# Four message-passing layers on one core: columns of three edge stages taken one chunk ahead, attention rows turned by ScalarE, wide one-hots, five columns in the first stage

## The chip, the core and the metric

The kernel runs on one core of a Trainium2 chip. The metric is the device time of one execution in microseconds. The core has TensorE (PE), VectorE (DVE), ScalarE (ACT), GpSimd (POOL) and SyncE (SP), each with its own queue of instructions, worked in order; the engines meet only at semaphores.

## What is computed

A graph of 12500 nodes with 32 features and 212500 directed edges, sorted by destination, goes through four layers. Each gathers rows of source nodes, forms a message per edge, sums the messages of each destination and normalises:

```python
x = _layernorm(x + _L0_gnn_ref(x, L0_gnn_W, src, dst), axis=-1)
x = _layernorm(x + _L1_gnn_ref(x, ..., src, dst), axis=-1)
x = _layernorm(x + _L2_gnn_ref(x, L2_gnn_W, L2_gnn_b, src, dst), axis=-1)
x = _layernorm(x + _L3_gnn_ref(x, edge_index, edge_attr_4, edge_attr_8, 12500, ...), axis=-1)
```

Layer 0 is `segment_sum(X[src], dst) @ W`. Layer 1 is graph attention with four heads and a GRU cell: softmax weights per destination over `leaky_relu(el[src] + er[dst])`, and `segment_sum(feat[src] * alpha, dst)`. Layer 2 is layer 0 with degree norms, where the degrees are counts of `src` and `dst`. Layer 3 is a tensor product with weights from a small radial network.

## The kernel before

The stages run one after the other with a barrier between them: edge stage, border stage (joins the partitions' sums), node stage, four times. This change touches the first three edge stages: `edge_stage_plain` for layers 0 ("e0", the first stage) and 2 (the third stage), and `edge_stage_attention` for layer 1 (the second).

**Tiling.** Each of the 128 partitions owns 1664 edges in a row, in 52 chunks of J = 32. All tiles by chunk have two buffers, b = 0 and 1, and the loops run over 26 pairs of chunks (i, b). For a chunk, 26 of the 32 rows per partition come by indirect DMA, issued by GpSimd one column of 128 rows at a time (L325, L1108). The other k = 6 columns come by TensorE, class `Columns`: VectorE makes one-hot picks out of a row of keys (`make_picks`, L276, ten instructions of 125 x 768), TensorE multiplies them with the node table held in SBUF as three bf16 parts (`product`, L294, 30 matmuls a column, into one PSUM bank), and VectorE takes the column with a mask (`take`, L308) and sums it into the row buffer (`put`, L312). `used` semaphores free the banks: six banks in the first stage, three in the second, four in the third. Then VectorE scans the chunk along its edges (L347, or L1230 in the second stage), and the sums are stored.

**Order around the change.** VectorE's order is written out by hand. In the first and third stage an iteration is: picks for the next chunk, wait for this chunk's row buffer, mask, take and put this chunk's columns, wait for the gathers, scan, and tell SyncE, which stores (L524); the landing of the store frees the buffer for GpSimd. TensorE makes the columns of the same chunk. In the first stage VectorE also makes one-hots of the edges' source and destination digits, 32 edges in four groups of OH = 8 (L624 and L625, 32 narrow compares a group), and TensorE counts them up (L680), to get the degrees; its order is six columns, then the four groups. There are two one-hot buffers, so the third group waits for the matmuls of the first. In the third stage TensorE, between columns, runs the two radial layers (L375, L367), and ScalarE their Silu (L408, L394) and the stores and loads of that network.

**Second stage.** Here an iteration is: scans of `er` (L1188), takes and puts of the six columns, wait for the gathers, logits and running maximum (L1200 to L1212), then `expo_ready`; picks for the next chunk; then ScalarE's exponentials `wexp` and `rowexp`; four multiplies of the gathered rows by the weights (L1219, which reads `gat` with the feature axis outside, so with a stride of 40 elements), after which `gat_free` lets GpSimd gather again; four long scans (L1230) with weight tiles `wide`, which ScalarE makes (L1156) into two PSUM buffers. ScalarE then turns the result (L1160 to L1162) and stores it.

Of the kernel before, what the change touches and what calls it, by code (L numbers as in the profile page):

```python
# [26 lines left out]
BF16 = mybir.dt.bfloat16  # L27
# [38 lines left out]
K0 = 6  # L66
# [291 lines left out]
def radial_tensor(nc, g, pe, rad, h1, r, column=None):  # L358
# [67 lines left out]
def edge_stage_plain(nc, g, name, table, rows, k, banks, weights=None):  # L426
# [6 lines left out]
    with ExitStack() as ph:  # L433
# [4 lines left out]
        col = Columns(nc, g, sb, name, table, k, D, banks) if k else None  # L438
        if first:
# [13 lines left out]
            iota_b = sb("iota_b", [P, P], BF16)  # L453
            high, low = sb("hist_high", [P, 2, J]), sb("hist_low", [P, 2, J])
            onehot_hi = sb("onehot_hi", [P, 2, 2, OH, P], BF16)
# [12 lines left out]
        with nc.Block() as block:  # L468
# [11 lines left out]
            def _(sp):  # L480
                if first:
# [7 lines left out]
                    if k:  # L489
                        col.load_table(sp)  # L490
# [8 lines left out]
                else:  # L499
# [3 lines left out]
                    if k:  # L503
                        col.load_table(sp)
# [5 lines left out]
                if k:  # L510
                    for b in range(2):
                        col.load_keys(sp, b, b)
                rows_v = rows[0:EROWS, :].rearrange("(p c) f -> p (c f)", p=P)
                with sp.Fori(0, PAIRS) as i:
                    for b in range(2):
                        if k:
                            sp.wait_ge(col.s.picks_made[b], i + 1)
                            sp.nop(nofuse=True)
                            col.load_keys(sp, i * 2 + (b + 2), b)
# [6 lines left out]
                for b in range(2):  # L526
                    sp.wait_ge(s.buf_free[b], 16 * PAIRS + 16)
                    sp.wait_ge(s.idx_in[b], 16 * PAIRS + 16)
                    if k:
                        sp.wait_ge(col.s.key_in[b], 16 * PAIRS + 16)  # L530
# [4 lines left out]
            def _(dve):  # L535
                if first:
# [5 lines left out]
                    nc.vector.tensor_copy(iota_b[:, :], g.iota_i[:, :])  # L542
# [39 lines left out]
                    nc.vector.scalar_tensor_tensor(g.low[:, :].rearrange("p (c j) -> p c j", j=KP), low_q, -float(TW), low_digit,  # L582
# [7 lines left out]
                if k:  # L590
                    col.split_vector(dve)
                    col.make_picks(dve, 0, 0)
                dve.drain()
                with dve.Fori(0, PAIRS) as i:
                    for b in range(2):
                        if k:
                            col.make_picks(dve, i + b, 1 - b)
                            dve.wait_ge(s.buf_free[b], 16 * i + 16)
# [1287 lines left out]
```

## Time and profile before

| | |
|---|---|
| median of 3 runs | 9587.53 us (9577.99 to 9592.54) |
| the profiled execution's own time | 9590.94 us |
| its span | 9589.2 us |
| PE busy | 6724.0 us, 70% |
| DVE busy | 6399.5 us, 67% |
| POOL busy | 6107.9 us, 64% |
| ACT busy | 1993.9 us, 21% |
| L294, column matmuls | 28080, 4356.8 us |

"Busy" is the time in which an engine worked on an instruction; shares are averages over stages with different limits. A timeline row gives the start of a run of equal instructions, its length, engine, line, output and input tiles, and in square brackets the idle time ahead of it and what ended that; "issue" means that the profile shows no wait. All times are in microseconds from the span's start unless marked ns.

### The profile page before, as it was taken

To read this page: it belongs to the slowest core of one execution; us is meant where nothing else is said; L and a number is where in the kernel's file an instruction comes from. 1 tells how busy PE (TensorE), PEld (TensorE's weight loads), DVE (VectorE), ACT (ScalarE), POOL (GpSimd) and SP (SyncE) were. 2 spreads that over 40 slices of the span, in tenths; PEclk is the share of its full clock that TensorE was granted. 3 is DMA by queue.
4 is the path that set the end of the run, shared out by engine and by line. 5 is a ranking of instruction groups with operands and counts; after the bars stand their busy time and mean duration, and the time that the engine had idled before them with its cause. 6 is when DMAs were issued, how large, how long until landed. Compare 5 with 4: busy or idle time off the path is not lost. (4 is left out here: it accounts for less than half of the span.)

```text
span 9589.2 us, 114620 instructions
## 1 busy us (share of the span) xinstructions
PE 6724.0 (70%) x36402; PEld 4521.0 (47%) x36402; DVE 6399.5 (67%) x17141; ACT 1993.9 (21%) x4715; POOL 6107.9 (64%) x6241
## 2 busy tenths in 40 slices
PE   5777777774276766667646999999946666666662
PEld 3555555552144444444434555555524445444452
DVE  6888888884267766776755444444437878778784
ACT  0000000000122232222223111111113433434331
POOL 5666666665655555555535777777657777777775
PEclk9888888885588888888877999999965555555555
DMA  1111111111022222222222222222222222222221
GB/s 55 29 29 29 26 29 29 29 29 35 19 74 64 65 69 69 64 65 74 64 62 68 65 67 67 68 68 68 62 54 45 50 50 53 47 54 53 48 53 30
DMA packets 328633, 498.27 MB, mean 52 GB/s; under 512 B 144152, under 2 KB 288093, under 8 KB 310589
## 3 DMA queue, kind: packets, MB, share of 16 engines
q0 software_dynamic: 199328, 111.99, 8.1%
q10 hardware_dynamic: 32760, 214.49, 6.7%
q1 hardware_dynamic: 96380, 170.32, 6.2%
q14 instruction: 151, 1.24, 0.0%
q8 instruction: 14, 0.23, 0.0%
HBM read 230.35 MB, written 266.00 MB: 52 GB/s over the span
## 5 line engine op out<-in xcount | busy, mean ns | idle before, releaser
L294 PE MATMUL ps<-e_col_parts,e_col_picks 125*128 125x320 bf16 (+1 forms) x28080 | 4356.8, 320 | 934.1 <-DVEq L277 421.9
L294 PEld LDWEIGHTS ps<-e_col_parts,e_col_picks 125*128 125x128 bf16 x28080 | 2856.5, 102 | 2504.8 <-issue 1219.6
L1625 POOL DMA_INDIRECT e_gat<-x,idx x1664 | 1710.2, 1028 | 522.7 <-issue 506.8
L1662 PE MATMUL ps<-w3p,e_h 65*128 65x256 f32 x3328 | 1457.9, 639 | 793.1 <-DVEq L1737 751.5
L1108 POOL DMA_INDIRECT e_gat<-table,idx x1352 | 1291.6, 955 | 1083.2 <-issue 716.9
L325 POOL DMA_INDIRECT e_rows<-in_x,idx x1352 | 1309.6, 969 | 866.3 <-issue 816.1
L325 POOL DMA_INDIRECT e_rows<-table,idx x1352 | 1302.7, 964 | 583.4 <-issue 536.7
L1662 PEld LDWEIGHTS ps<-w3p,e_h 65*128 65x128 f32 x3328 | 1095.2, 334 | 1155.2 <-DVEq L1737 831.0
L308 DVE TENSOR_TENSOR e_col_masked<-ps,e_col_mask 128x320 f32<-128x320 f32 (+1 forms) x936 | 461.7, 502 | 1658.0 <-PE ps L294 1631.9
L624 DVE TENSOR_SCALAR e_onehot_hi<-e_iota_b,e_hist_high 128x128 bf16<-128x128 bf16 x3328 | 879.1, 286 | 104.5 <-PE ps L680 104.5
L625 DVE TENSOR_SCALAR e_onehot_lo<-e_iota_b,e_hist_low 128x100 bf16<-128x100 bf16 x3328 | 867.8, 277 | 0.0
L1738 DVE TENSOR_REDUCE e_red<-e_prod 128x384 f32<-128x3072 f32 x208 | 697.4, 3353 | 24.8
L680 PE MATMUL ps<-e_onehot_lo,e_onehot_hi 128*125 128x100 bf16 x3328 | 304.0, 264 | 475.8 <-DVEq L627 475.8
L347 DVE TENSOR_TENSOR_SCAN e_rows<-cont,carry,e_rows 128x32 f32<-128x32 f32 x3328 | 621.2, 266 | 23.4 <-issue 23.4
L276 DVE TENSOR_SCALAR e_col_picks<-e_col_keys,key_of 125x768 bf16<-125x768 f16 x1590 | 540.3, 415 | 120.5 <-issue 117.4
L680 PEld LDWEIGHTS ps<-e_onehot_lo,e_onehot_hi 128*125 128x125 bf16 x3328 | 290.4, 183 | 489.8 <-issue 487.8
L1682 ACT ACTIVATE e_cv<-e_gat,e_sh 128x24 f32<-128x24 f32 x1664 | 519.1, 312 | 0.0
L1681 ACT ACTIVATE e_fac<-e_gat,e_sh 128x8 f32<-128x8 f32 x1664 | 476.8, 287 | 0.0
L885 POOL DMA_INDIRECT n_agg<-rows,n_nidx x400 | 386.6, 967 | 134.0 <-issue 120.1
L1733 DVE TENSOR_TENSOR e_prod<-ps,e_fac 128x1536 f32<-128x1536 f32 x208 | 364.1, 1750 | 154.4 <-ACT e_cv L1682 154.4
L1230 DVE TENSOR_TENSOR_SCAN e_msg<-ps,e_msg 128x1024 f32<-128x1024 f32 x208 | 459.4, 2272 | 4.3
L784 ACT ACT_TABLE_LOAD x1 | 1.3, 1283 | 2141.0 <-PEq L468 2141.0
(289 smaller groups left out, 4771.8 us busy)
## 6 DMA issues: line engine op xcount, KB each, us to landing
rows<-e_acc ACTq DMA_DIRECT2D x52, 2176.0 KB, 7.2
rows<-e_rows SPq DMA_DIRECT2D x104, 512.0 KB, 3.6
hidden<-e_h ACTq DMA_DIRECT2D x104, 512.0 KB, 5.3
e_h<-hidden SPq DMA_DIRECT2D x52, 1024.0 KB, 7.6
e_col_keys<-keys SPq DMA_DIRECT2D x161, 187.5 KB
e_gat<-x,idx POOLq DMA_INDIRECT x1664
rows<-e_out ACTq DMA_DIRECT2D x52, 512.0 KB, 2.7
e_rows<-in_x,idx POOLq DMA_INDIRECT x1352, 2.4
```

The source lines that it names most:

```text
L276: self.nc.vector.tensor_scalar(self.picks[:, b, t, :], self.keys[:, b, :], self.g.key_of[0:NP_, t:t + 1], None, ALU.is_equal)
L294: last = self.nc.tensor.matmul(out, self.picks[:, b, t, c * P:(c + 1) * P], self.parts[:, t, n].rearrange("p f j -> p (f j)"), start=(t == ...
L325: pool.indirect_dma_start(buf[:, b, j, :], None, table, bass.IndirectOffsetOnAxis(g.idx[:, b, j:j + 1], 0)).then_inc(s.rows_in[b], 16)
L347: nc.vector.tensor_tensor_scan(buf[:, b, :, f], cont, buf[:, b, :, f], carry[:, f:f + 1], ALU.mult, ALU.add)
L624: nc.vector.tensor_scalar(onehot_hi[:, h, e, c, :], iota_b[:, :], high[:, e, at:at + 1], None, ALU.is_equal)
L625: nc.vector.tensor_scalar(onehot_lo[:, h, e, c, :], iota_b[:, 0:NC_], low[:, e, at:at + 1], None, ALU.is_equal)
L680: last = nc.tensor.matmul(g.ps[0:NP_, e, 0:NC_], onehot_hi[:, h, e, c, 0:NP_], onehot_lo[:, h, e, c, :], start=False, stop=False)
L1108: pool.indirect_dma_start(gat[:, b, j, :], None, g.table1[:, :], bass.IndirectOffsetOnAxis(g.idx[:, b, j:j + 1], 0)).then_inc(s.rows_in[b] ...
L1625: pool.indirect_dma_start(gat[:, b, j, :], None, g.x3[:, :], bass.IndirectOffsetOnAxis(g.idx[:, b, j:j + 1], 0)).then_inc(s.rows_in[b], 16)
L1662: last = nc.tensor.matmul(g.ps[:, 4 * k + c // 2, (c % 2) * NTP:(c % 2 + 1) * NTP], h2[:, b, at:at + P], g.w3p[:, :], start=True, stop=True)
L1682: last = nc.scalar.mul(cv[:, b, j], gat[:, b, j, MUL:D].rearrange("p (u i) -> p i u", i=3), sh[:, b, j, 0:1])
L1738: v.tensor_reduce(red[:, c0:c1].rearrange("p c f w -> p (c f w)"), prod[:, k].rearrange("p c f w u -> p (c f w) u"), AX.X, ALU.add)
```

## The change

**Columns one chunk ahead.** In all three stages TensorE makes the columns of chunk 0 ahead of the loop, and in iteration n those of chunk n + 1; VectorE takes and puts them in iteration n as well, into the other row buffer. VectorE makes picks for two chunks ahead of the loop, and in iteration n those for chunk n + 2. So in `edge_stage_plain` the head of an iteration waits for the row buffer of the next chunk, and the picks stand behind the puts. In the second stage the takes and puts stand among the multiplies and the scans.

**Second stage.** ScalarE turns the gathered features of a chunk into a new tile `flat`; the multiplies read `flat`, and `gat_free` is given once ScalarE has turned and VectorE has read the logits. ScalarE's turn out and store of a chunk move into the next chunk's step, between its second and third weight tile.

**First stage.** K0 goes from 6 to 5: five columns by TensorE, 27 by gather, picks 640 wide, and five banks. A group of one-hots is made by four instructions over eight edges each (two of 128x1000, two of 128x800) in place of 32; one operand is an iota held in PSUM.

```diff
-K0 = 6
+K0 = 5
@@ radial_tensor @@
+    for c in range(K2):
+        column(0, 0, c)
     with pe.Fori(0, PAIRS) as i:
...
-                if column is not None:
-                    for c in range(m * K2 // RSTEPS, (m + 1) * K2 // RSTEPS):
-                        column(i, b, c)
+                for c in range(m * K2 // RSTEPS, (m + 1) * K2 // RSTEPS):
+                    column(i + b, 1 - b, c)
@@ edge_stage_plain, VectorE @@
                     for b in range(2):
-                        if k:
-                            col.make_picks(dve, i + b, 1 - b)
-                            dve.wait_ge(s.buf_free[b], 16 * i + 16)
-                            col.make_mask(dve, i, b)
-                            dve.drain()
-                        if k and not first:
+                        dve.wait_ge(s.buf_free[1 - b], 16 * i + (16 + 16 * b))
+                        col.make_mask(dve, i + b, 1 - b)
+                        dve.drain()
+                        if not first:
                             for c in range(k):
-                                col.take(dve, i, b, c)
+                                col.take(dve, i + b, 1 - b, c)
...
                                 for e in range(2):
-                                    for c in range(OH):
-                                        at = q * OH + c
-                                        nc.vector.tensor_scalar(onehot_hi[:, h, e, c, :], iota_b[:, :], high[:, e, at:at + 1], None, ALU.is_equal)
-                                        nc.vector.tensor_scalar(onehot_lo[:, h, e, c, :], iota_b[:, 0:NC_], low[:, e, at:at + 1], None,
-                                                                ALU.is_equal)
+                                    nc.vector.tensor_tensor(onehot_hi[:, h, e], bcast(iota_ps[:, 0:NP_], 1, OH),
+                                                            bcast(hi[:, e, cols], 2, NP_), ALU.is_equal)
+                                    nc.vector.tensor_tensor(onehot_lo[:, h, e], bcast(iota_ps[:, 0:NC_], 1, OH),
+                                                            bcast(lo[:, e, cols], 2, NC_), ALU.is_equal)
                                 dve.drain().then_inc(oh_made[h], 1)
                                 for c in mine:
-                                    col.put(buf[:, b, J - k + c, :], c)
+                                    col.put(buf[:, 1 - b, J - k + c, :], c)
+                        col.make_picks(dve, i + 1, b)
                         dve.wait_ge(s.rows_in[b], (16 * (J - k)) * i + 16 * (J - k))
@@ edge_stage_attention, ScalarE @@
+                def turn_in(i, b):
+                    act.wait_ge(put, i * 2 + (b + 1))
+                    act.wait_ge(s.rows_in[b], (16 * (J - k)) * i + 16 * (J - k))
+                    nc.scalar.activation(flat[:, b], gat[:, b, :, 0:D].rearrange("p j f -> p f j"), ACT.Copy).then_inc(flat_made, 1)
...
+                def step(i, b, before):
+                    turn_in(i, b)
+                    act.wait_ge(expo_ready, i * 2 + (b + 1))
+                    nc.scalar.activation(wexp, expo[:, 0], ACT.Exp)
+                    nc.scalar.activation(rowexp, expo[:, 1], ACT.Exp).then_inc(wexp_ready, 1)
+                    weights(i, b, (0, 1))
+                    if before:
+                        turn_out(*before)
+                    weights(i, b, (2, 3))
@@ edge_stage_attention, VectorE @@
-                        col.make_picks(dve, i + b, 1 - b)
+                        col.make_picks(dve, i + 1, b)
+                        dve.wait_ge(flat_made, i * 2 + (b + 1))
+                        dve.sem_inc(gat_free[b], 1)
                         dve.wait_ge(wexp_ready, i * 2 + (b + 1))
...
+                        take(0)
                         for h in range(H):
-                            v.tensor_tensor(msg[:, b, h], gat[:, b, :, 0:D].rearrange("p j f -> p f j"),
-                                            bcast(rowexp[:, h, :], 1, D), ALU.mult)
-                        dve.drain().then_inc(gat_free[b], 1)
+                            v.tensor_tensor(msg[:, b, h], flat[:, b], bcast(rowexp[:, h, :], 1, D), ALU.mult)
+                            if h in (0, 2):
+                                dve.drain()
+                                put_back(h // 2)
+                                take(h // 2 + 1)
```

The order of VectorE's instructions at the head of the first stage's loop, before (an "ISA" row sets up a wait or registers; in square brackets stand the semaphores waited for):

```order
L594 ISA
L276 TENSOR_SCALAR e_col_picks<-e_col_keys,key_of 125x768 [waits e0_col_key_in1]
L276 TENSOR_SCALAR e_col_picks<-e_col_keys,key_of 125x768 x9
L282 ISA [waits e0_buf_free0]
L282 TENSOR_TENSOR e_col_mask<-low,low_of 128x60
```

and in the changed kernel, to the end of the first group of one-hots:

```order
L598 ISA
L282 ISA [waits e0_buf_free1]
L282 TENSOR_TENSOR e_col_mask<-low,low_of 128x50
L306 ISA
L308 TENSOR_TENSOR e_col_masked<-ps,e_col_mask 128x320 [waits e0_col_made0]
L616 ISA
L619 ISA [waits oh_used0]
L619 TENSOR_TENSOR e_onehot_hi<-ps,e_hi 128x1000
L621 REGISTER_ALU
L621 TENSOR_TENSOR e_onehot_lo<-ps,e_lo 128x800
```

The picks have left the head, the wait is for the buffer of the chunk scanned last (`e0_buf_free1` in the first half), and the one-hots are few and wide.

VectorE at the end of an iteration's columns in the third stage, before, from the fifth take on:

```order
L308 TENSOR_TENSOR e_col_masked<-ps,e_col_mask 128x320
L312 TENSOR_REDUCE e_rows<-e_col_masked 128x32 x2
L632 ISA
L347 ISA
L347 SCALAR_TENSOR_TENSOR e_rows<-cont,carry,e_rows 128x32 x32
```

and in the changed kernel:

```order
L308 TENSOR_TENSOR e_col_masked<-ps,e_col_mask 128x320
L312 TENSOR_REDUCE e_rows<-e_col_masked 128x32 x2
L274 ISA
L276 TENSOR_SCALAR e_col_picks<-e_col_keys,key_of 125x768 x10
L627 ISA
L347 ISA
L347 SCALAR_TENSOR_TENSOR e_rows<-cont,carry,e_rows 128x32 x32
```

The ten picks, which TensorE's next column waits for, now stand between the last put and the scan.

VectorE in the second stage, the takes of a chunk before (each waits for its own bank):

```order
L308 TENSOR_TENSOR e_col_masked<-ps,e_col_mask 128x360 [waits e1_col_made0]
L308 TENSOR_TENSOR e_col_masked<-ps,e_col_mask 128x360 [waits e1_col_made1]
L312 TENSOR_REDUCE e_gat<-e_col_masked 128x36
L308 TENSOR_TENSOR e_col_masked<-ps,e_col_mask 128x360 [waits e1_col_made2]
L312 TENSOR_REDUCE e_gat<-e_col_masked 128x36
L306 REGISTER_ALU
L308 TENSOR_TENSOR e_col_masked<-ps,e_col_mask 128x360 [waits e1_col_made0]
```

and in the changed kernel, from the exponentials' copy to the second multiply and third:

```order
L1237 COPY e_den<-ps 128x128 [waits e1_flat,e1_wexp]
L1238 TENSOR_TENSOR e_into<-e_msg,ps 128x128
L306 ISA
L308 TENSOR_TENSOR e_col_masked<-ps,e_col_mask 128x360 [waits e1_col_made0]
L1241 TENSOR_TENSOR e_msg<-e_flat,ps 128x1024
L312 TENSOR_REDUCE e_gat<-e_col_masked 128x36
L308 TENSOR_TENSOR e_col_masked<-ps,e_col_mask 128x360 [waits e1_col_made1]
L1241 TENSOR_TENSOR e_msg<-e_flat,ps 128x1024 x2
```

The takes stand apart, with the multiplies (L1241) and further down the scans between them.

## Rows read from the trace of the kernel before

**Rows 1.** Busy time by stretch: the first, second and third edge stage.
```profile
core 0: us, PE busy (x) PEld busy (x) DVE busy (x) ACT busy (x) POOL busy (x), PEclk, DMA share, GB/s
143.00:2245.00 2102.00, 1610.41 (x12359) 1201.31 (x12357) 1832.03 (x9489) 1.65 (x2) 1238.88 (x1298) 0.83 0.12 28
...
2625.00:5000.00 2375.00, 1611.90 (x9143) 956.81 (x9140) 1627.92 (x2804) 666.69 (x497) 1246.05 (x1318) 0.84 0.23 67
...
5150.00:7040.00 1890.00, 1757.63 (x10194) 1053.82 (x10194) 806.22 (x2931) 332.92 (x446) 1306.44 (x1356) 0.96 0.28 66
```

**Rows 2.** Timeline of VectorE in the first stage, a chunk and what precedes it.
```profile
1080.01 3.38 DVE L276 TENSOR_SCALAR e_col_picks<-e_col_keys,key_of 125x768 bf16<-125x768 f16 x10 [3.47 <-issue]
...
1098.40 0.25 DVE L624 TENSOR_SCALAR e_onehot_hi<-e_iota_b,e_hist_high 128x128 bf16<-128x128 bf16 x1 [0.44 <-PE ps L680]
...
1104.21 0.88 DVE L308 TENSOR_TENSOR e_col_masked<-ps,e_col_mask 128x320 f32<-128x320 f32 x2
...
1110.28 0.88 DVE L312 TENSOR_REDUCE e_rows<-e_col_masked 128x32 f32<-128x320 f32 x2
...
1117.88 3.38 DVE L276 TENSOR_SCALAR e_col_picks<-e_col_keys,key_of 125x768 bf16<-125x768 f16 x10 [0.22 <-issue]
...
1139.39 0.25 DVE L624 TENSOR_SCALAR e_onehot_hi<-e_iota_b,e_hist_high 128x128 bf16<-128x128 bf16 x1 [3.29 <-PE ps L680]
```

**Rows 3.** Timeline of TensorE there: the six columns of a chunk.
```profile
1030.19 26.27 PE L294 MATMUL ps<-e_col_parts,e_col_picks 125*128 125x320 bf16 x180
```

**Rows 4.** The instructions of L1200, once a chunk: ns min/median/max, first and last start.
```profile
L1200 DVE TENSOR_TENSOR e_e<-e_gat,e_er x52: 399/400/402, 2606.2 to 4921.2; 128x128 f32<-128x128 f32 x52
```

**Rows 5.** Timeline of VectorE in the second stage.
```profile
3553.02 0.53 DVE L308 TENSOR_TENSOR e_col_masked<-ps,e_col_mask 128x360 f32<-128x360 f32 x1 [3.61 <-PE ps L294]
...
3566.21 8.27 DVE L1219 TENSOR_TENSOR e_msg<-e_gat,ps 128x1024 f32<-128x1024 f32 x4
...
3575.78 8.84 DVE L1230 TENSOR_TENSOR_SCAN e_msg<-ps,e_msg 128x1024 f32<-128x1024 f32 x4
```

**Rows 6.** Timelines of GpSimd, ScalarE and TensorE in the second stage.
```profile
2623.65 0.94 POOL L1108 DMA_INDIRECT e_gat<-table,idx  x1 [0.30 <-issue]
...
3540.22 7.22 ACT L1162 ACTIVATE e_acc<-e_msg 128x4096 f32<-128x4096 f32 x1
...
3541.66 15.90 PE L294 MATMUL ps<-e_col_parts,e_col_picks 125*128 125x360 bf16 x90 [4.82 <-DVE e_col_masked L308]
```

**Rows 7.** Third stage: timelines of TensorE and VectorE, and one stretch with its clock.
```profile
6110.03 2.05 PE L367 MATMUL ps<-e_h,w 128*128 128x512 f32 x2 [2.26 <-ACT e_h L408]
6111.87 10.35 PE L294 MATMUL ps<-e_col_parts,e_col_picks 125*128 125x320 bf16 x60
...
6130.74 8.31 PE L294 MATMUL ps<-e_col_parts,e_col_picks 125*128 125x320 bf16 x60
...
6141.00 4.24 PE L294 MATMUL ps<-e_col_parts,e_col_picks 125*128 125x320 bf16 x30
...
6139.51 1.04 DVE L312 TENSOR_REDUCE e_rows<-e_col_masked 128x32 f32<-128x320 f32 x2
...
6110.00:6114.00 4.00, 3.97 (x10) 1.86 (x11) 3.23 (x10) 1.16 (x2) 3.09 (x4) 0.50 0.65 183
```

**Rows 8.** Costliest groups of the page: a tensor-tensor from PSUM in the last edge stage.
```profile
L1733 DVE TENSOR_TENSOR e_prod<-ps,e_fac 128x1536 f32<-128x1536 f32 x208 | 364.1, 1750 | 154.4 <-ACT e_cv L1682 154.4
```

**Rows 9.** Timelines of SyncE and GpSimd in the first stage, after a scan.
```profile
1036.02 0.35 SPq L524 DMA_DIRECT2D rows<-e_rows  x1
...
1039.70 0.95 POOL L325 DMA_INDIRECT e_rows<-in_x,idx  x1 [7.92 <-issue]
```

**Rows 10.** Groups by line in the second stage: count, busy us, mean ns, idle before.
```profile
L1108 POOL DMA_INDIRECT e_gat<-table,idx x1248 | 1180.3, 946 | 998.0 <-issue 673.2 <-DVEq L1221 324.7
...
L1200 DVE TENSOR_TENSOR e_e<-e_gat,e_er 128x128 f32<-128x128 f32 x48 | 19.2, 400 | 5.5 <-issue 3.7
...
L1208 DVE TENSOR_TENSOR e_expo<-e_e,e_top 128x128 f32<-128x128 f32 x48 | 14.0, 292 | 3.6
```

**Rows 11.** Groups by line in the last edge stage, 7500 to 9300: the gathers.
```profile
L1625 POOL DMA_INDIRECT e_gat<-x,idx x1350 | 1389.1, 1029 | 411.4 <-issue 411.4
```

More of the change, by code:

```diff
@@ L437, in edge_stage_plain @@
         first = weights is not None
-        col = Columns(nc, g, sb, name, table, k, D, banks) if k else None
+        col = Columns(nc, g, sb, name, table, k, D, banks)
         if first:
@@ L1094, in edge_stage_attention @@
         turned = [g.sem(f"e1_turned{b}") for b in range(2)]
+        put, flat_made = g.sem("e1_put"), g.sem("e1_flat")
         with nc.Block() as block:
@@ L1139, in _ @@
                 pe.wait_ge(col.s.table_made, 1)
+                for c in range(k):
+                    col.product(pe, 0, 0, c)
                 with pe.Fori(0, PAIRS) as i:
@@ new lines, in turn_out @@
+                def turn_out(i, b):
+                    act.wait_ge(s.buf_free[b], 16 * i + 16)
+                    act.wait_ge(s.scanned[b], i + 1)
+                    nc.scalar.activation(acc[:, b, :, 0:H], top[:, b].rearrange("p h j -> p j h"), ACT.Copy)
+                    nc.scalar.activation(acc[:, b, :, H:2 * H], den[:, b].rearrange("p h j -> p j h"), ACT.Copy)
+                    nc.scalar.activation(acc[:, b, :, 2 * H:ROW1], msg[:, b].rearrange("p h f j -> p j (h f)"), ACT.Copy)\
+                        .then_inc(turned[b], 1)
+                    act.wait_ge(turned[b], i + 2)
+                    act.dma_start(rows_v[:, chunk_cols(i, b, ROW1)], acc[:, b].rearrange("p j f -> p (j f)"))\
+                       .then_inc(s.buf_free[b], 16)
@@ new lines, in step @@
+                def step(i, b, before):
[7 more added lines that the diff above has]
+                    weights(i, b, (2, 3))
+                step(0, 0, None)
+                with act.Fori(0, PAIRS - 1) as i:
+                    step(i, 1, (i, 0))
+                    step(i + 1, 0, (i, 1))
@@ L1168, in _ @@
+                step(PAIRS - 1, 1, (PAIRS - 1, 0))
+                turn_out(PAIRS - 1, 1)
             @block.vector
@@ L1180, in _ @@
                 col.split_vector(dve)
-                col.make_picks(dve, 0, 0)
+                for b in range(2):
+                    col.make_picks(dve, 0, b)
+                col.make_mask(dve, 0, 0)
+                dve.drain()
+                for c in range(k):
+                    col.take(dve, 0, 0, c)
+                    dve.drain()
+                    col.put(gat[:, 0, J - k + c, 0:D + H], c)
+                dve.drain().then_inc(put, 1)
                 with dve.Fori(0, PAIRS) as i:
                     for b in range(2):
+                        take = lambda c: col.take(dve, i + b, 1 - b, c)
+                        put_back = lambda c: col.put(gat[:, 1 - b, J - k + c, 0:D + H], c)
                         cont = g.cont[:, chunk_cols(i, b)]
```

153 lines of the change are left out of this document (67 added, 86 removed).

## The prediction

> **What bounds the kernel now.** I read first the table by stretches [rows 1], which holds the three edge stages that the change touches. In the first (143 to 2245 us) VectorE is busy 1832 of 2102 us; in the second (2625 to 5000) no engine passes 1628 of 2375; in the third (5150 to 7040) TensorE is busy 1758 of 1890. So the stages have three limits, and I went to the timeline of one chunk in each; a stage runs 52 chunks in 26 pairs.
>
> *First stage.* No engine alone sets the pace; a ring of TensorE and VectorE does. VectorE starts the third group at 1098.40 and at 1139.39, 40.99 us apart, both times released by L680 [rows 2]. In between: third and fourth group on VectorE (to 1110.28), their matmuls, then six columns, 180 matmuls in 26.27 us [rows 3], then the first group's matmuls, which free the buffer. The 3.47 us for which VectorE stands still ahead of L276 in every second chunk [rows 2] lie inside that ring and cost nothing now.
>
> *Second stage.* L1200 comes 52 times between 2606.2 and 4921.2: 45.39 us a chunk [rows 4]. VectorE takes its six columns in a row and waits 3.61 us for each of the later ones [rows 5], and a little longer for the first of these, about 12 us a chunk; TensorE in its turn stops because picks and banks come late. GpSimd issues a gather each 1.24 to 1.25 us (0.94 and 0.30 ahead of it, [rows 6]), 32.5 us for 26, and idles for the rest.
>
> *Third stage.* TensorE goes from column to column with the radial layers between them, and stops once a pair, 2.26 us, for ScalarE; after that stop the granted clock is 0.50, the 1.2 GHz level, from 6110 to 6114, and 60 column matmuls take 10.35 us in place of 8.31 [rows 7].
>
> **The change, part by part.**
>
> *Wide one-hots.* Per group of eight columns 32 compares go (5.4 us from 1098.40 to the put) and four stay, 1000, 800, 1000 and 800 elements, read from PSUM. The nearest rows are tensor-tensor from PSUM: 1536 elements in 1.750 us [rows 8], and 320 elements, two in 0.88 us, so 0.48 each at a spacing of 0.40 [rows 2]. That is 1.04 ns an element and some 0.07 us a step: 1.11 and 0.91 us, 4.04 a group, 4.4 with its drains. The dear end is the 2.07 us of each multiply at L1219 for 1024 elements (8.27 for four, [rows 5]), 2 ns an element; the cheap end is half of 1.04. I take 1.04: the compare has no operand with a long stride, which is what makes L1219 slow (below).
> In the rows a narrow compare costs 0.16 us (32 in 5.4 less the drains), and its 100 to 128 elements would be half of that at most by the spacing of picks (768 in 0.34, [rows 2]): small steps, dear starts. The Trainium skill, "VectorE: DVE Perf Modes", section "The perf-mode tier table (the rule you actually need)", speaks against the edit: a bf16 tensor-scalar in SBUF has the 4x mode, a tensor-tensor with a PSUM operand only 1x. By elements alone the wide form would be four times dearer; by the rows it is 4.0 us against 5.1.
>
> *Five columns in the first stage.* 150 matmuls in place of 180: 26.27 x 5/6 = 21.9, and I take 22.4, since the loss at the start of a burst does not shrink. Picks are 640 wide: 3.05 us by width, at most 3.38. GpSimd gets a 27th gather, 33.8 us a chunk, hidden as long as the ring is longer.
>
> *A chunk ahead, first stage.* The picks move from the head of the chunk (beside the store) to behind the fourth group, and the head now waits for the other buffer, whose rows have only just been scanned. That store is issued at 1036.02 and frees the buffer at 1039.70, when GpSimd restarts [rows 9]: 3.7 us that the 3.4 us of picks cover today. Queued behind it are mask, takes and one-hots.
> The ring: third group 4.4, put and two takes 1.2, fourth group 4.4, puts 0.8, picks 3.15, columns 22.4, first matmuls 1.0: 37.4 us. VectorE's own chain: from third group to picks 13.95, scan and copy 6.7 (1110.28 to 1117.88 [rows 2] less the two puts), stall 3.7, mask 0.7, first two groups with take and put 10.4, last put and take 0.8: 36.2. So the ring still ends last, at 37.4, 3.6 below 40.99. Over 51 chunks 183 us, less 18 for the columns of chunk 0, which are now taken ahead of the loop: **-165 us**. Bounds of the period: 33.8 (GpSimd) and 41.
>
> *A chunk ahead, second stage.* Takes of the next chunk stand between multiplies and scans, with columns long made, so the 12 us of waits go. The multiplies read a turned copy. Two rows price the stride: the same 128 elements take 400 ns at L1200 from the gathered rows and 292 at L1208 [rows 10], 0.85 ns an element; 2.07 - 0.87 = 1.2 us, so 3.5 us less for four. ScalarE pays 1.0 to 2.0 us for turning (L1162 turns 4096 in 7.22 [rows 6]), early, while VectorE makes 3.4 us of picks. VectorE's chunk: 45.4 - 12 - 3.5 = about 30 us. ScalarE's turn out of the previous chunk (7.22 + 0.8) ends some 5 us before the third weight tile is wanted. TensorE needs 90 matmuls twice, 15.90 each with its slow start [rows 6]: 31.8 at most. GpSimd's 32.5 us is the longest: it becomes the bound, as its buffer is free after the turn and not after the multiplies. It restarts at about 2615 (columns and first L1200 as now, 2.5 us later, and 6.6 more to the turn and the picks), then 50 chunks of 32.5 and a landing of 2.4: the last L1200 at 4243 instead of 4921.2, -678; the tail behind it is longer by about 4 (puts among the scans, four more table rows): **-674 us**. Bounds: 33.4 us a chunk if the multiplies stay at 2.07 (-610), and -690.
>
> *A chunk ahead, third stage.* Here it costs. The picks for the chunk after next now stand behind the sixth take and put. These end at 6140.55 ([rows 7], 6139.51 + 1.04); picks 3.4 later, 6144.0; but TensorE is at its next column at 6141.00. It stops 3.0 us in every chunk. By the 2.26 us stop, a stop also costs 2.0 us in the columns after it and 0.9 in the layer before them (L367, 2.05 us, [rows 7]); I take 2.5. Chunks that start a pair have 5.2 us already (2.26 and about 3.0 of slow matmuls, which the new stop swallows, since ScalarE then gets its time): +0.3; the other +5.5. Together 5.8 x 26 = 151, and 25 for six columns ahead of the loop, 4 of picks at the end: **+180 us**. Bounds +49 (clock keeps up) and +315 (both stops stay). The store stall of 3.7 us is hidden here, as VectorE is busy only 806 of 1890 us [rows 1].
>
> **Sum.** -165 - 674 + 180 = -659. The profiled execution took 9590.9 us (span 9589.2), so 8932; the median lies 3.4 lower: **8930 us**.
>
> **Rivals.**
> 1. *Gathers slow down once GpSimd never rests.* In the last edge stage, where it never does, the mean is 1029 ns [rows 11] against 946 in the second stage [rows 10], 0.083 us more. In the second stage that is 26 x 0.083 x 50 = +108: 9038. For it: that stage; against: its large loads are absent here.
> 2. *Wide compares at 1.36 ns an element or more.* 16 of them, 14400 elements a chunk, add 4.8 us to VectorE's chain, which then needs 41: the first stage gains nothing, 9115.
> 3. *The slower side: wide compares past 2.08 ns an element.* The other two stages give back 494, less 18; the first stage has to lose 476/51 = 9.3 us a chunk, a VectorE chain of 50.2, that is 14 us more for 14400 elements over 1.11. At the 2.2 ns of the scans (8.84 us for 4096 [rows 5]) it is 52 us a chunk and about 9690. Against it: L1733's 1.14 from the same memory.
> 4. *Third stage unhurt* (TensorE's clock holds over the 3.0 us): 8800.
> 5. *The 3.47 us stop stays.* It falls on every second chunk, at the head of VectorE's loop; in the new order it would lie on VectorE's chain, 36.2 + 1.7 = 37.9, over the ring by 0.5: +26, 8956. The loop shrinks from 392 listed instructions to 189 and I take the stop as gone.
> Of such stops the Trainium skill says in "Runtime: NRT & Kernel Launch", section "Instruction fetch mechanics", that a branch back to instructions no longer held forces a fetch; by that rule a short loop loses it. The trace agrees so far that only this, the longest VectorE loop, has it.
> 6. *The change does not do what it says:* the second stage stays with VectorE at 36 us, say because takes still meet unmade columns: +175, 9105.
>
> **How the numbers follow.** Forecast 0.48 (own range 8860 to 9010), rival 1 0.15, rival 2 0.08, rival 3 0.04, rival 4 0.10, rival 5 0.07, rival 6 0.08. The range 8800 to 9110 takes in all but 2, 3 and the ends of 4 and 6. A measurement of this kernel tells 0.2% from no change. Only rival 3 is slower: faster 0.95, same 0.01, slower 0.04.
>
> **What would show it.** First stage: third groups 37.4 us apart, the wide compares at 1.2 and 1.0 us, 3.7 us idle ahead of L282, no stop at the loop's head. Second: GpSimd's gathers without a pause, L1200's successor each 32.5 us, VectorE waiting for gathers. Third: a TensorE wait of 3.0 us on the picks in every chunk, and the chunk that begins a pair no longer waiting for ScalarE. I am wrong if VectorE still waits for columns in the second stage, or if gathers take over 1.3 us.

## The result, and the profile after

The changed kernel takes **8964.9 us** (median of 4 runs, 8959.8 to 8966.4) against 9583.6 us of the kernel before on the same chip (4 runs, 9578.0 to 9592.5): a ratio of 0.9353, 95% interval 0.9336 to 0.9369. The forecast was 8930, 35 us lower. The two profiled spans differ by 624.6 us, the forecast's sum was 659.

Where the time went is read from anchors, that is from the start of the same instruction in both traces:

| stretch | measured, us | forecast, us |
|---|---|---|
| up to the first gather of the second edge stage (2516.98 to 2359.3) | -157.7 | -165 |
| from there to ScalarE's first table part of the third (5168.2 to 4344.0) | -666.5 | -674 |
| from there to the first gather of the last edge stage (7178.3 to 6551.9) | +197.8 | +180 |
| the rest (9589.2 to 8964.6) | +1.8 | 0 |

The table by stretches of the changed kernel, for the first three edge stages, answers to [rows 1] (columns: stretch, length, then busy time and count of PE, PEld, DVE, ACT and POOL, granted TensorE clock, DMA share, GB/s):

```profile
110.00:2080.00 1970.00, 1459.70 (x11132) 1081.47 (x11130) 1577.32 (x3668) 1.65 (x2) 1287.49 (x1350) 0.82 0.12 30
2448.00:4140.00 1692.00, 1499.39 (x9349) 934.29 (x9346) 1452.14 (x2821) 750.84 (x521) 1241.55 (x1301) 0.95 0.31 93
4567.00:6410.00 1843.00, 1657.61 (x9321) 981.34 (x9319) 727.59 (x2690) 291.65 (x405) 1166.72 (x1219) 0.94 0.24 61
```

No engine is busy all the time in any of them. In the second stage GpSimd's 1241.55 us leave out the 0.30 us ahead of each gather; with them its 1301 gathers fill the stretch up to the last one, which starts at 4091.4.

**First stage.** Timeline of VectorE over one chunk (start, length, engine and line, operation, tiles, count, idle time before and what ended it); it answers to [rows 2]:

```profile
1018.84 0.21 DVE L282 TENSOR_TENSOR e_col_mask<-low,low_of 128x50 f32<-128x50 f32 x1 [3.12 <-DMA rows<-e_rows]
...
1032.91 1.20 DVE L619 TENSOR_TENSOR e_onehot_hi<-ps,e_hi 128x1000 bf16<-128x1000 f32 x1 [3.18 <-PE ps L671]
...
1043.33 3.11 DVE L276 TENSOR_SCALAR e_col_picks<-e_col_keys,key_of 125x640 bf16<-125x640 f16 x10
...
1056.45 0.21 DVE L282 TENSOR_TENSOR e_col_mask<-low,low_of 128x50 f32<-128x50 f32 x1 [3.26 <-DMA rows<-e_rows]
...
1070.40 1.20 DVE L619 TENSOR_TENSOR e_onehot_hi<-ps,e_hi 128x1000 bf16<-128x1000 f32 x1 [3.06 <-PE ps L671]
```

The third groups stand 37.49 us apart, both released by TensorE, as the forecast had it (37.4). Over the whole stage the period is 37.7 (L282 from 110.7 to 2032.7, 51 steps). The wide compare takes 1.2 us, the picks 3.11, and the wait for the store is there, 3.1 to 3.3 us. At the head of the loop stands only this wait, alike in both halves of a pair; a stop beside it would hardly show here, and narrow_picks_early below settles that. The ring is the circle in which VectorE waits for TensorE's matmuls and TensorE for VectorE's picks and one-hots. TensorE's side of it:

```profile
1009.29 22.56 PE L294 MATMUL ps<-e_col_parts,e_col_picks 125*128 125x320 bf16 x150 [2.27 <-DVEq L277]
1031.69 2.00 PE L671 MATMUL ps<-e_onehot_lo,e_onehot_hi 128*125 128x100 bf16 x32
```

"DVEq L277" is the release at the end of the picks: TensorE stands still for them, then needs 22.56 us for 150 matmuls.

**Second stage.** VectorE's timeline and, below it, the groups by line:

```profile
3210.13 0.40 DVE L1219 TENSOR_TENSOR e_e<-e_gat,e_er 128x128 f32<-128x128 f32 x1 [3.02 <-DMA e_gat<-table,idx]
3213.06 3.55 DVE L276 TENSOR_SCALAR e_col_picks<-e_col_keys,key_of 125x768 bf16<-125x768 f16 x10 [0.20 <-issue]
...
3242.81 0.40 DVE L1219 TENSOR_TENSOR e_e<-e_gat,e_er 128x128 f32<-128x128 f32 x1 [2.66 <-DMA e_gat<-table,idx]
```
```profile
L1241 DVE TENSOR_TENSOR e_msg<-e_flat,ps 128x1024 f32<-128x1024 f32 x208 | 247.6, 1211 | 0.0
...
L1148 ACT ACTIVATE e_flat<-e_gat 128x1024 f32<-128x1024 f32 x52 | 114.2, 2195 | 542.7 <-DMA e_gat<-table,idx 467.8 <-DVEq L1264 44.3 <-DVEq L1205 30.5
```

What ends VectorE's waits is now a gather's landing (119.0 us in 43 times), no longer a column as in [rows 5] (622.7 us in 155 times there). The period is 32.26 us (L1219 52 times from 2448.6 to 4093.8) against 45.39 [rows 4]. The multiplies take 1211 ns each, forecast 1.2 us; the turn takes 2195, above the bound of 2.0.

**Third stage.** TensorE's timeline, to be held against [rows 7]:

```profile
5505.50 1.12 PE L367 MATMUL ps<-e_h,w 128*128 128x512 f32 x2
5509.70 7.13 PE L294 MATMUL ps<-e_col_parts,e_col_picks 125*128 125x320 bf16 x30 [3.08 <-DVEq L277]
...
5529.03 4.24 PE L294 MATMUL ps<-e_col_parts,e_col_picks 125*128 125x320 bf16 x30
...
5549.09 5.91 PE L294 MATMUL ps<-e_col_parts,e_col_picks 125*128 125x320 bf16 x30 [3.25 <-DVEq L277]
```

One column is 4.24 us undisturbed and 7.13 or 5.91 behind the stop; over the stage's 51 stops it is 5.54 to 7.18, 6.12 on average. The table by stretches gives the granted clock around it:

```profile
5490.00:5506.00 16.00, 15.65 (x96) 9.59 (x94) 3.14 (x8) 2.28 (x4) 12.04 (x14) 1.00 0.09 13
5510.00:5514.00 4.00, 4.00 (x17) 2.27 (x16) 4.00 (x24) 0.00 (x0) 3.08 (x4) 0.50 0.90 218
```

It is at full speed (2.4 GHz) until the stop and at 0.50, the 1.2 GHz level, for the first 4 us of matmuls behind it. The stop is on the picks, in 51 chunks, as forecast.

### The profile page after: what moved, and what is told of

Same layout as the page of the kernel before. It is cut to its first block and busy times, and to the rows that moved or that the text cites. A ratio compares the mean times of both kernels' runs of the same rounds, so it can differ in the third digit from the quotient of the medians.

```text
span 8964.6 us, 107266 instructions
## 1 busy us (share of the span) xinstructions
PE 6515.4 (73%) x35352; PEld 4397.4 (49%) x35352; DVE 5939.1 (66%) x11177; ACT 2083.3 (23%) x4742; POOL 6171.5 (69%) x6293
## 5 line engine op out<-in xcount | busy, mean ns | idle before, releaser
L294 PE MATMUL ps<-e_col_parts,e_col_picks 125*128 125x320 bf16 (+1 forms) x27030 | 4153.0, 318 | 747.5 <-ACT e_col_parts L264 298.1
L294 PEld LDWEIGHTS ps<-e_col_parts,e_col_picks 125*128 125x128 bf16 x27030 | 2736.5, 102 | 2232.0 <-issue 921.6
L325 POOL DMA_INDIRECT e_rows<-in_x,idx x1404 | 1357.7, 967 | 668.9 <-issue 668.9
L619 DVE TENSOR_TENSOR e_onehot_hi<-ps,e_hi 128x1000 bf16<-128x1000 f32 x416 | 495.3, 1191 | 168.7 <-PE ps L671 168.7
L276 DVE TENSOR_SCALAR e_col_picks<-e_col_keys,key_of 125x768 bf16<-125x768 f16 (+1 forms) x1620 | 548.8, 410 | 8.8 <-issue 5.2
L409 ACT ACTIVATE e_h<-ps,b 128x512 f32<-128x512 f32 x208 | 142.9, 687 | 1281.4 <-PE ps L377 1281.1
```

The source lines that it names most:

```text
L276: self.nc.vector.tensor_scalar(self.picks[:, b, t, :], self.keys[:, b, :], self.g.key_of[0:NP_, t:t + 1], None, ALU.is_equal)
L294: last = self.nc.tensor.matmul(out, self.picks[:, b, t, c * P:(c + 1) * P], self.parts[:, t, n].rearrange("p f j -> p (f j)"), start=(t == ...
L325: pool.indirect_dma_start(buf[:, b, j, :], None, table, bass.IndirectOffsetOnAxis(g.idx[:, b, j:j + 1], 0)).then_inc(s.rows_in[b], 16)
L619: nc.vector.tensor_tensor(onehot_hi[:, h, e], bcast(iota_ps[:, 0:NP_], 1, OH), bcast(hi[:, e, cols], 2, NP_), ALU.is_equal)
```

## The experiments

Twelve kernels ran in three groups, each timed beside the kernel before (medians 9598.5, 9593.6 and 9600.0 us). Deltas are against the changed kernel's 8964.9 unless another is named; between groups about 0.2%, 18 us, is not told apart.

### Third stage: are the picks the loss?

**picks_early_third.** The picks go to the head of VectorE's chunk, and SyncE loads their keys a chunk earlier:

```diff
+ if not first:
+     col.make_picks(dve, i + 1, b)
  dve.wait_ge(s.buf_free[1 - b], 16 * i + (16 + 16 * b))
...
- col.make_picks(dve, i + 1, b)
+ if first:
+     col.make_picks(dve, i + 1, b)
```

> The changed kernel with one move in the third edge stage: the picks for the chunk after next are made at the head of VectorE's chunk, ahead of the wait for the store, and SyncE loads their keys one chunk earlier. Theory (TensorE's 3.1 us stop on the picks, and the slow clock behind it, are the whole loss of that stage but for the columns ahead of the loop): the pair falls from 76.8 us back to the 70.2 of the kernel before, 6.6 x 26 = 172 less, so 8965 - 172 = 8793 us; TensorE no longer waits for picks, and the stop for ScalarE at the start of a pair comes back. Rival (taking columns a chunk ahead disturbs the radial layers in itself, wherever the picks stand): less than 40 us come back, 8925 or more.

Measured: 8786.0 us (8767.4 to 8810.0), -179; ratio 0.9149 (0.9123 to 0.9175). TensorE's timeline at the start of a pair:

```profile
5323.03 1.73 PE L367 MATMUL ps<-e_h,w 128*128 128x512 f32 x2 [2.09 <-ACT e_h L409]
5324.55 9.41 PE L294 MATMUL ps<-e_col_parts,e_col_picks 125*128 125x320 bf16 x60
```

The stop on the picks is gone, and the stop for ScalarE is back, 49.1 us in 25 times (47.7 in the kernel before). The rival falls: taking the columns ahead does not disturb the radial layers. Where the picks stand decides.

**early_both_k2_5.** The next version (picks early in both stages), with five columns in the third:

```diff
- K2 = 6
+ K2 = 5
- edge_stage_plain(nc, g, "e2", g.table2, g.rows2, K2, (0, 1, 6, 7))
+ edge_stage_plain(nc, g, "e2", g.table2, g.rows2, K2, (0, 1))
```

> The version with the picks at the head in first and third stage (8611 us) with five columns in place of six in the third stage (two banks in place of four). Theory (TensorE is the bound there, and GpSimd's 27 gathers of 1.25 us, 67.5 us a pair, are close behind its 70.2): two columns of 4.2 us less for TensorE make it 61.8 us a pair, GpSimd takes over at 67.5: 2.7 x 26 = 70 less, 8541 us. Rival (with two banks TensorE waits for the bank to be taken, 2 us a column): no gain, 8611 or more.

Measured: **8525.0 us** (8524.1 to 8528.3), 86 below its own base of 8611.2; ratio 0.8884 (0.8869 to 0.8899), the best of all. TensorE no longer sets the pace: a pair takes 67.2 us in place of 70.2 (L282 from 4318.5 to 5931.2, 24 pairs), as GpSimd's 67.5 had it. The two banks cost something, but not two us a column:

```profile
5358.58 6.87 PE L294 MATMUL ps<-e_col_parts,e_col_picks 125*128 125x320 bf16 x30 [3.20 <-DVE e_col_masked L308]
```

Such waits for a bank sum to 72.2 us in 22 times. VectorE now waits for gathers at its scans, 213.7 us in 43 times, so GpSimd does set the pace, as expected. The 86 us are 16 more than the 70 expected: 3.0 us a pair rather than 2.7, and a column less ahead of the loop.

### First stage: what gains, what costs?

**picks_early_both.** The same move without its condition, in both stages.

> The same move of the picks in the first edge stage too. Theory (the first stage is a ring of TensorE and VectorE in which the 3.1 us of picks stand): the ring falls from 37.5 to 34.4 us, still over the 33.8 us of GpSimd's 27 gathers, 3.1 x 51 = 158 less: 8793 - 158 = 8635 us. The picks then cover the 3.2 us wait for the store, too. Rival (GpSimd cannot keep its 33.8 us, since its buffer is freed only when the store has landed, and it pauses 3.7 us for it): the period stays at 36.5 us or more and 50 us or less are gained, 8743 or more.

Measured: 8611.2 us (8609.8 to 8623.1), 175 below picks_early_third; ratio 0.8972 (0.8954 to 0.8989). VectorE's third groups, and TensorE between them:

```profile
1018.17 1.20 DVE L636 TENSOR_TENSOR e_onehot_hi<-ps,e_hi 128x1000 bf16<-128x1000 f32 x1 [2.44 <-PE ps L689]
...
1052.30 1.20 DVE L636 TENSOR_TENSOR e_onehot_hi<-ps,e_hi 128x1000 bf16<-128x1000 f32 x1 [2.86 <-PE ps L689]
```
```profile
1029.56 21.68 PE L294 MATMUL ps<-e_col_parts,e_col_picks 125*128 125x320 bf16 x150
1051.08 2.00 PE L689 MATMUL ps<-e_onehot_lo,e_onehot_hi 128*125 128x100 bf16 x32
```

34.13 us apart. The columns start without a wait and take 21.68 us in place of 22.56: a stop ahead of a burst costs its own length and 0.9 us more. GpSimd's 33.8 us did not stand in the way.

**store_wait_late.** In the first stage VectorE's wait for the store moves behind the first group:

```diff
- dve.wait_ge(s.buf_free[1 - b], 16 * i + (16 + 16 * b))
  col.make_mask(dve, i + b, 1 - b)
...
  dve.drain().then_inc(oh_made[h], 1)
+ if q == 0:
+     dve.wait_ge(s.buf_free[1 - b], 16 * i + (16 + 16 * b))
```

> The changed kernel, first edge stage only: VectorE waits for the store of the other buffer not at the head of its chunk but just ahead of the first put, behind mask, first take and first group of one-hots, so that this wait of 3.2 us is hidden. Theory (the ring through the columns sets the pace and the wait lies beside it): no change, 8965 us within 0.2%, third groups still 37.5 us apart. Rival (the store wait is on the path): 3.2 x 51 = 163 less, 8802 us.

Measured: 8957.7 us (8954.8 to 8960.8), -7, within 0.1%; ratio 0.9328 (0.9311 to 0.9345).

```profile
1033.17 1.20 DVE L620 TENSOR_TENSOR e_onehot_hi<-ps,e_hi 128x1000 bf16<-128x1000 f32 x1 [5.65 <-PE ps L674]
...
1070.79 1.20 DVE L620 TENSOR_TENSOR e_onehot_hi<-ps,e_hi 128x1000 bf16<-128x1000 f32 x1 [6.00 <-PE ps L674]
```

The store's 3 us are gone and stand again in the wait for TensorE, 5.65 and 6.00 in place of 3.18 and 3.06; the period stays at 37.6. A wait of 162 us in the list of waits was worth nothing, the picks' 3.1 us beside it 175.

**old_order_first.** The first stage in the old order, with wide compares and five columns kept:

```diff
- for b in range(2):
-     col.make_picks(dve, 0, b)
+ col.make_picks(dve, 0, 0)
...
- dve.wait_ge(s.buf_free[1 - b], 16 * i + (16 + 16 * b))
- col.make_mask(dve, i + b, 1 - b)
+ col.make_picks(dve, i + b, 1 - b)
+ dve.wait_ge(s.buf_free[b], 16 * i + 16)
+ col.make_mask(dve, i, b)
...
- col.product(pe, i + b, 1 - b, c)
+ col.product(pe, i, b, c)
```

> The changed kernel with the first edge stage back in the old order (picks of the next chunk at the head, columns taken in their own chunk, none ahead of the loop), but with the wide compares and five columns; second and third stage as changed. Theory (the gain of the first stage is the wide compares' and the fifth column's; taking columns a chunk ahead brought nothing there and cost the 3.1 us of picks in the ring): period 34.1 us as with the picks moved to the head, 3.2 x 51 = 163 less than the changed kernel, and 18 less ahead of the loop: 8960 - 181 = 8780 us. Rival (the columns a chunk ahead are what takes the waits for columns away, so the old order has them again): 37.5 us or more, 8940 or more.

Measured: 8766.4 us (8763.5 to 8769.9), -198.5; ratio 0.9136 (0.9121 to 0.9151).

```profile
1034.57 1.20 DVE L616 TENSOR_TENSOR e_onehot_hi<-ps,e_hi 128x1000 bf16<-128x1000 f32 x1 [2.50 <-PE ps L713]
...
1052.07 3.31 DVE L276 TENSOR_SCALAR e_col_picks<-e_col_keys,key_of 125x640 bf16<-125x640 f16 x10 [0.58 <-issue]
...
1068.70 1.20 DVE L616 TENSOR_TENSOR e_onehot_hi<-ps,e_hi 128x1000 bf16<-128x1000 f32 x1 [2.19 <-PE ps L713]
```

34.13 us, the same ring as with the picks moved, and no columns ahead of the loop: (37.7 - 34.1) x 51 + 18 = 202. So in this stage the new order was a loss of some 200 us inside a gain of 158. What gained were the compares and the fifth column.

**old_order_both.** The third stage in the old order as well:

```diff
  for c in range(m * K2 // RSTEPS, (m + 1) * K2 // RSTEPS):
-     column(i + b, 1 - b, c)
+     column(i, b, c)
```

> First and third edge stage back in the old order, with the wide compares and five columns in the first; only the second stage takes its columns a chunk ahead. Theory (the order cost the first stage 181 us and the third 198 us, and the second stage gains by itself): 8780 - 198 = 8582 us, below the 8611 of the version with the picks moved in both. Rival (the stages bear on each other, or the old order brings back a wait in the third stage that the moved picks had taken away): 8611 or more.

Measured: 8568.1 us (8560.8 to 8576.1), 198.4 below the one before; ratio 0.8931 (0.8916 to 0.8946). The third stage gives back what it had lost (197.8), within the 15 us over which these runs spread; no effect of one stage on the other shows. It is 43 us below picks_early_both, about what the columns ahead of the two loops cost in the forecast, 18 and 25. With five columns in the third stage too it might be faster than 8525; that was not run.

**narrow_onehots.** The changed kernel with the narrow compares:

```diff
- nc.vector.tensor_tensor(onehot_hi[:, h, e], bcast(iota_ps[:, 0:NP_], 1, OH),
-                         bcast(hi[:, e, cols], 2, NP_), ALU.is_equal)
+ for c in range(OH):
+     at = q * OH + c
+     nc.vector.tensor_scalar(onehot_hi[:, h, e, c, :], iota_b[:, 0:NP_], high[:, e, at:at + 1], None, ALU.is_equal)
```

> The changed kernel with the 32 narrow compares a group of the kernel before in place of the four wide ones, their operands in SBUF, all else as changed. Theory: a group takes 5.4 us in place of 4.0, so the ring (third and fourth group) needs 37.5 + 2.6 = 40.1 us and VectorE's own chain 34.4 + 5.2 + 0.5 for two copies = 40.1 us; the stop of 3.47 us at the head of every second chunk comes back with the long loop and lies on VectorE's chain, 41.8 us on average. 2.6 to 4.3 us over 51 chunks: 9100 to 9185 us. Rival (the stop does not come back, because its cause was the place of the wait and not the length of the loop): 9100 with no idle time ahead of the first instruction of the loop. Second rival (the wide form brings nothing): 8965.

Measured: 9098.7 us (9095.2 to 9102.0), +134; ratio 0.9477 (0.9459 to 0.9494). The period is 40.3 us (L282 from 110.0 to 2164.0), at the lower end of what was expected. VectorE's chain and the ring are equally long; VectorE waits for TensorE only 18.9 us in the stage. At the head of two successive chunks:

```profile
1039.72 0.21 DVE L282 TENSOR_TENSOR e_col_mask<-low,low_of 128x50 f32<-128x50 f32 x1 [3.22 <-DMA rows<-e_rows]
```
```profile
1080.90 0.21 DVE L282 TENSOR_TENSOR e_col_mask<-low,low_of 128x50 f32<-128x50 f32 x1 [3.75 <-DMA rows<-e_rows]
```

Every second wait is longer, by half a us here and one at the next, not by 3.47. That leaves two readings: no stop came back, or it runs beside the store's wait. The next kernel was made to tell them apart.

**narrow_picks_early.** Narrow compares, but on picks_early_both, where no wait for a store stands at the head of the loop.

> The version with the picks at the head of the chunk in the first and third stage (8611 us), with the narrow compares of the kernel before in the first. At the head of the loop there is no wait for the store here that could hide a stop. Theory 1 (the long loop brings the 3.47 us stop back at its head, once a pair, on VectorE's chain): VectorE's own chain is 31.3 + 5.6 = 36.9 us, 38.6 with half a stop, against a ring of 34.1 + 2.6 = 36.7: 38.6 - 34.1 = 4.5 us a chunk more, 8611 + 230 = 8840 us, and about 3.5 us idle ahead of the picks once a pair. Theory 2 (no stop, because it came from what stood at the loop's head and not from its length): 36.9 - 34.1 = 2.8 a chunk, 8611 + 143 = 8755 us, and no idle time there.

Measured: 8821.9 us (8808.5 to 8828.2), 211 above its base; ratio 0.9201 (0.9184 to 0.9219).

```profile
1024.78 3.17 DVE L276 TENSOR_SCALAR e_col_picks<-e_col_keys,key_of 125x640 bf16<-125x640 f16 x10 [3.12 <-issue]
```
The list of waits over the stage (total us, times, longest):
```profile
DVE e_col_picks L276 <- issue: 83.9, 25, 3.6
```
and in picks_early_both, with the same head and the short loop:
```profile
DVE e_col_picks L276 <- issue: 14.8, 25, 0.7
```

The stop is back, 3.4 us once a pair, where the short loop has 0.6. The stop goes with the loop's length, and in narrow_onehots it lay beside the store's wait. The period is 38.0 us (L282 from 113.7 to 2053.5) where 38.6 had been expected. By the Trainium skill, "Runtime: NRT & Kernel Launch", section "Instruction fetch mechanics", a branch back to instructions that are no longer held forces a fetch; by that rule a long body stops at its head and a short one doesn't, and these runs agree; that the stop is a fetch is not itself to be seen in a trace. So the wide compares bring more where no wait covers the head: 3.9 us a chunk here (38.0 to 34.1), where they brought 2.6 in narrow_onehots.

**six_columns_first.** The changed kernel with `K0 = 6` and banks (2, 3, 5, 6).

> The changed kernel with six columns in the first stage in place of five. Theory (all 30 matmuls of a column lie in the ring, and the picks' extra width too): 21.7 x 6/5 - 21.7 = 4.3, and 0.3 for the picks, 4.6 us a chunk, 4.6 x 51 = 235 more, and 4 more ahead of the loop: 8960 + 239 = 9199 us. Rival (VectorE's own chain of 34.4 us and GpSimd's 33.8 are so near to the ring that the fifth column brought only part): half or less, 9080 us.

Measured: 9177.1 us (9170.3 to 9187.6), +212; ratio 0.9563 (0.9546 to 0.9580).

```profile
1028.27 26.13 PE L294 MATMUL ps<-e_col_parts,e_col_picks 125*128 125x320 bf16 x180 [2.70 <-DVEq L277]
```

26.13 against 22.56 us and 0.4 more wait for the picks: 4.0 here. Over the stage the bursts vary from 25.9 to 27.6 us and average 26.6, and the period grew by 4.2 (41.9), so nearly all of the column lies in the ring. The expected 4.6 was 4.3 for a fifth of the burst without a stop and 0.3 for the picks.

The parts of the first stage nearly add up: 134 us for the wide compares and 212 for the fifth column, less 199 for the order, make 147, and the stage gained 158. The two gains were measured only in the new order.

### Second stage: who bounds it?

**one_gather_fewer** and **three_gathers_fewer**, here for one:

```diff
- for j in range(J - k):
+ for j in range(J - k - 1):
...
+ v.memset(gat[:, :, J - k - 1:J - k, :], 0.0)
```

> The changed kernel, second edge stage only: GpSimd gathers 25 columns a chunk in place of 26; one column of rows is left out of the computation (set to zero once), VectorE and ScalarE do all their work as before. Theory (GpSimd is the bound there, 1.25 us a gather): 1.25 x 51 = 64 us less, 8960 - 64 = 8896 us. Rival (VectorE is the bound and its waits for gathers are an accident of order): no change, 8960 us.

Measured: 8899.8 us (8899.5 to 8908.2), -65; ratio 0.9283 (0.9267 to 0.9300). The period falls from 32.26 to 31.05 us, by about one gather. The rival is out: GpSimd is the bound.

> As the run with one gather fewer, but three columns of rows are left out, 23 gathers a chunk, 28.8 us. Theory (VectorE's own chunk is 29.7 us, as its time without waits in the trace says, and takes over as the bound): 32.3 - 29.7 = 2.6 us a chunk, 2.6 x 51 = 133 less, 8827 us. Rival (VectorE's own chunk is shorter, GpSimd stays the bound): 3.75 x 51 = 191 less, 8769 us. Second rival (VectorE needs 31.5 us or more, nearly as long as the gathers): 40 us or less are gained, 8920.

Measured: 8837.3 us (8835.2 to 8841.6), -128; ratio 0.9217 (0.9200 to 0.9233). The period is 29.79 us and no longer follows the gathers' 28.8:

```profile
3220.97 0.40 DVE L1220 TENSOR_TENSOR e_e<-e_gat,e_er 128x128 f32<-128x128 f32 x1
...
3250.82 0.39 DVE L1220 TENSOR_TENSOR e_e<-e_gat,e_er 128x128 f32<-128x128 f32 x1
```

No idle time stands ahead of L1220 any more: 29.8 us is VectorE's own chunk, 2.5 under GpSimd's.

**multiplies_strided.** No turn by ScalarE; `gat_free` is then given behind the multiplies, not ahead of them:

```diff
- turn_in(i, b)
...
- v.tensor_tensor(msg[:, b, h], flat[:, b], bcast(rowexp[:, h, :], 1, D), ALU.mult)
+ v.tensor_tensor(msg[:, b, h], gat[:, b, :, 0:D].rearrange("p j f -> p f j"), bcast(rowexp[:, h, :], 1, D), ALU.mult)
```

> The changed kernel, second edge stage only: ScalarE does not turn the rows in, and the four multiplies read the gathered rows at their long stride, as in the kernel before; the order of everything else is as changed. Theory: each multiply takes 2.07 us in place of 1.21, VectorE's own chunk grows from 29.7 to 33.1 us and passes the 32.3 of GpSimd by 0.8: 0.8 x 51 = 41 us more, 9001 us; VectorE no longer waits for gathers. Of the 667 us that the stage gained, 3.4 x 51 = 175 of VectorE's time are the turn's, but only these 41 count. Rival (the turn carries a large part of the gain): 175 us more, 9135. Second rival (ScalarE's turn delays VectorE somewhere as much as it saves): no change, 8960.

Measured: 9024.8 us (9021.6 to 9030.0), +60; ratio 0.9412 (0.9395 to 0.9428).

```profile
L1233 DVE TENSOR_TENSOR e_msg<-e_gat,ps 128x1024 f32<-128x1024 f32 x208 | 439.7, 2135 | 0.0
```

The mean of a multiply is 2135 ns, not the 2.07 us that I had used: VectorE's chunk is 29.8 + 4 x 0.92 = 33.5, and the period is 33.43 (L1213 from 2448.5 to 4153.5). The turn saves 3.7 us of VectorE's time and brings 1.2 of them, since GpSimd is next. Of the stage's 667 us these are 60. By subtraction the other 607 belong to the new order: columns a chunk ahead, and ScalarE's turn out moved into the next chunk. How they split between these two is not shown; the second stage in the old order was not run.

## Why the prediction was right, and where it missed

*What bounds each stage* held in all three. The first is a ring (store_wait_late, picks_early_both and six_columns_first each change it by what stands in the ring), the second is GpSimd's, the third TensorE's.

*Wide one-hots*, 1.11 and 0.91 us by 1.04 ns an element: measured 1.19 and 0.98 as length and 2.0 us for the two by their starts. Rivals 2 and 3 fall with it. In narrow_onehots the short compares follow each other at 0.16 us, 5.2 us a group against 4.0, and that kernel is 134 us slower: here the number of instructions cost more than the elements.

*First stage, -165:* -158. The ring forecast at 37.4 is 37.5 in the chunk shown and 37.7 on average, and the loop, from its first mask (L282, 87.25 before and 110.7 now) to its last (2186.3 and 2032.7), gained 177 us and not 183. Its start came 23 us later and not 18, and the stretch behind it is 4 shorter. VectorE's own chain was mis-sized: 36.2 forecast, 37.5 less the 3.1 of waiting for TensorE = 34.4 measured. It was not last, so this cost nothing. What the forecast did not ask is which of its three edits gains. It had the picks' 3.15 us in the new ring, and the old ring had none; it did not draw the conclusion that the new order itself loses here, which old_order_first shows (198 us).

*Rival 5, the stop at the head of the loop:* gone, as forecast; narrow_picks_early shows that it goes with the loop's length.

*Second stage, -674:* -667. GpSimd's 32.5 us are 32.26, VectorE's "about 30" are 29.8. The turn was under-priced (2195 ns over a bound of 2.0 us), with no effect: the time is hidden behind VectorE's picks. Rival 1 (gathers slow down without rest) falls: 954 ns a gather against 946. Rival 6 falls with the period.

*Third stage, +180:* +198, the step that missed. The mechanism was right, the term of the loop was mis-sized. The forecast had 3.0 us for the stop, 2.5 for the slow clock behind it, and 5.2 us of an old stop swallowed once a pair, 151 in all. Summed over the stage, in the groups by line, TensorE's columns behind the stop:

```profile
L294 PE MATMUL ps<-e_col_parts,e_col_picks 125*128 125x320 bf16 x9540 | 1427.9, 313 | 222.1 <-DVEq L277 160.7 <-ACT e_col_parts L264 61.4
```
and in the kernel before:
```profile
L294 PE MATMUL ps<-e_col_parts,e_col_picks 125*128 125x320 bf16 x9360 | 1338.2, 304 | 0.0
```

The stops are 160.7 us, the same 9360 matmuls in the loop are slower by 1427.9 less 26.2 (the 180 ahead of the loop) less 1338.2 = 63.5, and what goes is the wait for ScalarE, 47.7, and 12.9 in L367 (242.8 to 229.9). That is 163.6, or 6.3 a pair and not 5.8. Two terms were off, in opposite directions. The columns behind a stop lose 6.12 less 4.24 = 1.9 us on average and not 2.5, while the stop is 3.15 and not 3.0: over 51 stops 9.9 a pair where the forecast had 11.0. The old stop was read from one dear pair, where two columns took 10.35 us; over the stage the bursts of two columns average 8.62 against 8.31 undisturbed, so four of them lose 1.2 us a pair, L367 0.5 and the wait 1.8: 3.6 in place of 5.2. The two errors nearly cancel, and that was luck. The columns ahead of the loop are 26 us (25 forecast). The remaining 8 us of the 198 lie at the ends of the stage (4 were forecast) and are in no single row. Rival 4 falls: the clock did not hold.

*Two side figures* do not follow from their own terms: a second stage at 33.4 us a chunk would be about -629 and not -610, and rival 3 at 52 us a chunk about 9675 and not 9690. Neither enters the forecast.

*The sum*, 8932 against 8965: 34 us short, of which the first stage has 7, the second 8, the third 18 and the rest 2 (rounded).

## What to carry to other kernels

When a step moves by a chunk, ask of everything that it issues whose ring it enters. The same new order took 12 us of waits a chunk out of the second stage, but in the first and third it put 3 us of picks between VectorE and TensorE, and each of these stages ran about 200 us faster in the old order. Undo a compound change stage by stage and edit by edit: a forecast of the sum that holds within 0.4% still hid 397 us. In a ring, take away only what stands in it: a 3 us wait beside it was worth nothing, 3 us inside it 175 us.

## What the runs showed of the hardware that I had not expected

- A stop of TensorE costs more than its length. Behind 3.1 us of standing still a 4.24 us column took 7.13 or 5.91 us (6.12 on average), with the granted clock at 0.50 for 4 us; ahead of the 150-matmul burst of the first stage 2.3 us of stop went with another 0.9 (22.56 against 21.68). The price is no constant: with six columns, behind stops of 2.5 to 2.7 us, 180 matmuls took 25.9 to 27.6 us, where 6/5 of 21.68 is 26.0.
- The stop at a long loop's head (3.4 us) runs beside a semaphore wait at the same place. With the wait for the store there, the two together showed as 3.7 to 4.3 us of idle time, the wait alone as 3.2 to 3.5; without the wait the stop showed as 3.4 of its own. An edit that removes such a wait can so uncover the stop.
- A strided operand costs VectorE 0.92 us for 1024 elements (2135 against 1211 ns), about 0.9 ns an element.
